# Queries computed between the key steps of cross attention, head attention's row operations moved, and the third tile kept in SBUF

## The diff under test

The stage for the queries is gone; its work is in the opening of cross attention. The first context chunk is loaded first, and ScalarE and VectorE split it; x is normalised and turned ahead of the first key step, and the query matmuls stand behind the fourth of the eight key steps. Only the compact queries go to DRAM (1 MB); each unit's load spreads them by four transfers into tiles that were zeroed once, each transfer into 32 partitions. W_K and W_V are loaded as context chunks come in.

Reductions of head attention move from the turning phase to the value phase; row maximum, shift, exponentials and row sums each move one or two steps on. The third tile's attended rows aren't stored and reloaded but are turned from SBUF in the next stage. The three bias rows, x and the stored tiles are loaded before the weight slabs, and the slabs come in another order (0 and 4 after the last reduction but ahead of 3 and 5 to 8).

```diff
         kT_hi = sb("kT_hi", [P, 2, SP_], F32R)
         kT_lo = sb("kT_lo", [P, 2, SP_], F32R)
+        qbd = sb("qbd", [P, 2, 2, 2, P], F32R)
         vv = sb("vv", [P, ST, 4, 2, 64], F32R)
-        qbd = sb("qbd", [P, 2, 2, 2, P], F32R)
...
+        first = nc.sbuf_base - 4 * (512 * ST + 4 * SP_ + 1024 * 2)
+        size = 4 * KD * D
...
+        def early(n, name, dt=F32):
+            return nc.alloc_sbuf_tensor_at("q_" + name, [P, 4, 512], dt, offset=first + size * n)
+        xn, wq_raw = early(0, "xn"), early(1, "wq_raw")
+        wq_lo, wq_hi = early(1, "wq_lo", F32R), early(2, "wq_hi", F32R)
+        xnT_hi, xnT_lo = early(3, "xnT_hi", F32R), early(4, "xnT_lo", F32R)
+        q_hi, q_lo = early(5, "q_hi", F32R), early(6, "q_lo", F32R)
...
@@ -329,7 +190,11 @@
                 sp.dma_start(c_raw[:, :, chunk(c)], a["ctxT"][NCH * b + c]).then_inc(c_loaded[c], 16)
 
             def load_queries(u, h):
-                sp.dma_start(f32(qbd[:, h].rearrange("p x g n -> p (x g n)")), a["qbd_dram"][u]).then_inc(qbd_loaded[h], 16)
+                sp.wait_ge(q_stored[h], 32)
+                for i in range(4):
+                    r = slice(32 * i, 32 * i + 32)
+                    sp.dma_start(f32(qbd[r, h].rearrange("p x g n -> p (x g) n")[:, :, 64 * (i % 2):64 * (i % 2) + 64]),
+                                 a["q_dram"][h, r, :, L * (u // 2):L * (u // 2) + L]).then_inc(qbd_loaded[h], 16)
 
             def load_slab(t, w):
...
@@ -345,7 +210,9 @@
             def load_x(t):
                 if t:
                     sp.wait_ge(x1_stored, 16 * t)
+                    sp.wait_ge(w01_done, 2 * t)
                 sp.dma_start(x1[:], a["x"][P * t:P * t + P]).then_inc(xt_loaded, 16)
+                sp.dma_start(row, a["rows"][0:1]).then_inc(row_loaded, 16)
 
             def store_on(t):
...
-            sp.wait_ge(zero_done, 1)
-            sp.dma_start(row[32:33, :], a["rows"][0:1]).then_inc(row_loaded, 16)
+            load_chunk(0, 0)
+            sp.dma_start(xn[:], a["x"].rearrange("(t p) d -> p t d", p=P)).then_inc(qx_loaded, 16)
+            sp.dma_start(wkv_raw[:, :, 0:D], a["w_qkv"][1]).then_inc(wkv_loaded[0], 16)
+            sp.dma_start(ident[:], a["identity"]).then_inc(ident_loaded, 16)
+            sp.dma_start(wq_raw[:], a["w_qkv"][0]).then_inc(qw_loaded, 16)
+            sp.dma_start(bk[:], a["b_K"]).then_inc(bk_loaded, 16)
+            sp.dma_start(bq[:], a["b_Q"]).then_inc(bq_loaded, 16)
+            load_chunk(0, 1)
+            load_chunk(0, 2)
+            sp.dma_start(wkv_raw[:, :, D:], a["w_qkv"][2]).then_inc(wkv_loaded[1], 16)
+            load_chunk(0, 3)
+            sp.dma_start(bv[:], a["b_V"]).then_inc(bv_loaded, 16)
+            sp.wait_ge(zeros_done, 1)
+            for h in range(2):
+                sp.wait_ge(q_lo_done, 2 * h + 2)
+                for x, part in enumerate((q_hi, q_lo)):
+                    sp.dma_start(a["q_dram"][h, :, 2 * x:2 * x + 2], f32(part[:, 2 * h:2 * h + 2])).then_inc(q_stored[h], 16)
+            sp.wait_ge(q_stored[1], 32)
+            for h in range(2):
+                load_queries(h, h)
             sp.dma_start(small["lam4"][:], a["lambdas"].partition_broadcast(P)).then_inc(small_loaded, 16)
             sp.dma_start(small["cols1"][:], a["ln1"]).then_inc(small_loaded, 16)
             for b in range(B):
                 unit(b, 0)
                 unit(b, 1)
             sp.wait_ge(v_full, B * 14)
-            for s in (1, 2, 3, 4):
-                sp.dma_start(keep["slabs"][s], a["slabs"][s]).then_inc(keep["w_loaded"][s], 16)
+            for r, line in enumerate(keep["rows"]):
+                if r == 0:
+                    sp.wait_ge(w01_done, 2 * (TT - 1))
+                sp.dma_start(line, a["rows"][r:r + 1]).then_inc(keep["row_loaded"], 16)
             sp.wait_ge(x1_stored, 16 * (TT - 1))
             sp.dma_start(x1[:], a["x"][P * (TT - 1):]).then_inc(keep["x_loaded"], 16)
+            sp.dma_start(keep["x1_in"], a["x1_dram"].rearrange("(t p) d -> p t d", p=P)).then_inc(keep["tiles_loaded"], 16)
+            sp.wait_ge(on_stored, 16 * (TT - 2))
+            sp.dma_start(keep["on_in"], a["on_dram"].rearrange("(t p) d -> p t d", p=P)).then_inc(keep["tiles_loaded"], 16)
+            for s in (1, 2):
+                sp.dma_start(keep["slabs"][s], a["slabs"][s]).then_inc(keep["w_loaded"][s], 16)
             sp.wait_ge(red_done, 24 * (TT - 1))
-            sp.dma_start(slab[:], a["slabs"][0].rearrange("p k n -> p (k n)")).then_inc(keep["w_loaded"][0], 16)
-            store_on(TT - 2)
-            for s in (5, 6):
-                sp.dma_start(keep["slabs"][s], a["slabs"][s]).then_inc(keep["w_loaded"][s], 16)
-            sp.dma_start(keep["x1_in"], a["x1_dram"].rearrange("(t p) d -> p t d", p=P)).then_inc(keep["tiles_loaded"], 16)
-            sp.wait_ge(on_stored, 16 * (TT - 1))
-            sp.dma_start(keep["on_in"], a["on_dram"].rearrange("(t p) d -> p t d", p=P)).then_inc(keep["tiles_loaded"], 16)
-            for s in (7, 8):
-                sp.dma_start(keep["slabs"][s], a["slabs"][s]).then_inc(keep["w_loaded"][s], 16)
+            for s in (0, 4, 3, 5, 6, 7, 8):
+                place = slab[:].rearrange("p (k n) -> p k n", k=KD) if s == 0 else keep["slabs"][s]
+                sp.dma_start(place, a["slabs"][s]).then_inc(keep["w_loaded"][s], 16)
...
+            for c in range(1, NCH):
                 split(0, c)
+            pool.wait_ge(bv_loaded, 16)
             for b in range(B):
...
+                    if b == 0 and h == 0 and n == 0:
+                        pe.wait_ge(wkv_lo_done, 1)
                     if h == 0 and m == 0:
...
 
+                if (b, h, v) == (0, 0, 0):
+                    pe.wait_ge(wkv_lo_done, 2)
...
+                    if k == 0:
+                        pe.wait_ge(xn_done, t + 1)
+                    ins = nc.tensor.transpose(ps[:, 4 + k, P * t:P * t + P], xn[:, t, P * k:P * k + P], ident[:])
+                ins.then_inc(tr_full, 1)
             for n in range(8):
                 for half in range(2):
                     keys(0, 0, n, half)
+                if n == 3:
+                    pe.wait_ge(wq_lo_done, 1)
+                    pe.wait_ge(xT_lo_done, KD)
+                    for G in range(KD):
+                        for k in range(KD):
+                            ins = mm3(nc, ps[:, 4 + G], wq_hi[:, k, P * G:P * G + P], wq_lo[:, k, P * G:P * G + P],
+                                      xnT_hi[:, k], xnT_lo[:, k], k == 0, k == KD - 1)
+                        ins.then_inc(q_full, 1)
             for b in range(B):
...
                     values(b, h, v)
-                    if v == 1 and h == 1 and old is not None:
+                    if v == 2 and h == 1 and old is not None:
...
                             root(TT - 2)
 
-            for n in range(8):
+            act.wait_ge(ones_done, 1)
+            nc.scalar.activation(q_std[:], ones[:, 0:TT], ACT.Sqrt)
+            act.wait_ge(c_loaded[0], 16)
+            nc.scalar.copy(c_hi[:, :, chunk(0)], c_raw[:, :, chunk(0)]).then_inc(split_hi, 1)
+            act.wait_ge(wkv_loaded[0], 16)
+            nc.scalar.copy(wkv_hi[:, :, 0:D], wkv_raw[:, :, 0:D]).then_inc(wkv_hi_done, 1)
+            act.wait_ge(q_step, 3)
+            nc.scalar.activation(q_std[:], q_veps[:], ACT.Sqrt).then_inc(q_std_done, 1)
+            act.wait_ge(qw_loaded, 16)
+            nc.scalar.mul(wq_hi[:], wq_raw[:], scale).then_inc(wq_hi_done, 1)
+            act.wait_ge(bk_loaded, 16)
+            for m in range(KD):
+                act.wait_ge(tr_full, m + 1)
+                nc.scalar.copy(xnT_hi[:, m], ps[:, 4 + m]).then_inc(xT_hi_done, 1)
+            for n in range(4):
+                keys(0, 0, n)
+            act.wait_ge(bqs_done, 1)
+            for G in range(KD):
+                act.wait_ge(q_full, G + 1)
+                nc.scalar.activation(q_hi[:, G], ps[:, 4 + G], ACT.Identity, bias=bqs[:, G:G + 1]).then_inc(q_hi_done, 1)
+            act.wait_ge(wkv_loaded[1], 16)
+            nc.scalar.copy(wkv_hi[:, :, D:], wkv_raw[:, :, D:]).then_inc(wkv_hi_done, 1)
...
@@ -943,24 +871,24 @@
 
             def behind_values(b, h, v):
                 t = tile_in(b)
-                if t and h == 0 and v < 3:
-                    reduce(t - 1, 21 + v)
+                if t and h == 0 and v < 4:
+                    reduce(t - 1, 20 + v)
                 if t and h == 0 and v == 5:
                     mean_square(t - 1)
                 t = tile_at(b)
                 if t is None:
                     return
-                if h == 0 and v in (0, 1, 3, 4, 6):
-                    reduce(t, (0, 1, None, 2, 3, None, 4)[v])
-                if h == 1:
-                    if v == 0:
-                        less_max(t)
-                    if v == 2:
-                        row_sum(t)
-                    if b == B - 1 and v in (4, 5, 6):
-                        reduce(t, 12 + v)
-                    if b == B - 1 and v == 6:
```

(156 more changed lines are left out.)

45 lines of the change are left out of this document (28 added, 17 removed).

## The computation

```python
x = x + cross_attention(layernorm(x), ctx_1024)        # x 8 x 64 x 512, ctx 8 x 1601 x 512, 16 heads of 32
x = x + attention_and_feed_forward(layernorm(x))       # att: softmax over heads within a token, rmsnorm, Wo; then 512 -> 2048 -> 512
x = x + experts(layernorm(x))                          # 32 experts, 6 per token, and a shared one

# cross attention
Q = (x_q @ W_Q + b_Q); K = (x_k @ W_K + b_K); V = (x_k @ W_V + b_V)      # 16 heads each
attn = softmax(Q @ K.T / sqrt(32)); out = (attn @ V) @ W_O + b_O
# attention of the second stage, per token: 32 x 32 scores between heads
att = softmax(nan_to_num(q @ k.T))
att2 = att[first halves] - lam * att[second halves]
out = rmsnorm(att2 @ v) * (1 - LAMBDA_INIT) @ Wo.T + bo
```

## Baseline

| what | before |
|---|---|
| median of 3 runs | 1602.88 us (1597.31 to 1603.54) |
| profiled execution, own time | 1600.43 us |
| its span | 1598.5 us |
| granted TensorE clock, mean | 0.967 |
| TensorE busy | 1474.9 us, 92% |
| VectorE, ScalarE, GpSimd busy | 849.6, 556.0, 589.4 us |
| HBM read, written | 158.36 MB, 22.02 MB |

### Its profile

One profiled execution on the slowest core, in us unless ns is written; L12 is line 12 of the kernel. 1 busy time (PEld: TensorE's weight loads), 2 busy tenths in 40 slices (PEclk: granted clock), 3 DMA queues, 4 the chain that ended last, 5 costly groups with the idle time before them and its releaser, 6 DMA issues. The chain is left out here.

```text
span 1598.5 us, 23726 instructions
## 1 busy us (share of the span) xinstructions
PE 1474.9 (92%) x8826; PEld 1188.6 (74%) x8826; DVE 849.6 (53%) x2171; ACT 556.0 (35%) x1035; POOL 589.4 (37%) x281
## 2 busy tenths in 40 slices
PE   3399999999999999999999999859998989999994
PEld 3389999989898998898998899735665645555552
DVE  6245455545467664458674458746811534444442
ACT  4033533434533534534534435312211103222231
POOL 5510501401544930635840626415600023434442
PEclk9699999999999999999999999979999899999997
DMA  2500201202200201300211300270001569999998
GB/s 107 202 8 21 70 7 46 78 7 85 92 8 21 76 34 68 115 3 6 97 34 47 109 27 1 112 283 1 1 1 35 221 246 306 336 334 334 343 337 288
DMA packets 58063, 181.67 MB, mean 114 GB/s; under 512 B 6130, under 2 KB 23026, under 8 KB 47860
## 3 DMA queue, kind: packets, MB, share of 16 engines
q1 hardware_dynamic: 47796, 156.28, 27.0%
q0 software_dynamic: 10176, 24.12, 6.2%
HBM read 158.36 MB, written 22.02 MB: 113 GB/s over the span
## 5 line engine op out<-in xcount | busy, mean ns | idle before, releaser
L65 PE MATMUL ps_x<-wkv_hi,c_hi 128*128 128x256 f32 (+1 forms) x832 | 241.8, 291 | 0.0
L67 PE MATMUL ps_x<-wkv_hi,c_lo 128*128 128x256 f32 (+1 forms) x832 | 234.9, 282 | 0.0
L66 PE MATMUL ps_x<-wkv_lo,c_hi 128*128 128x256 f32 (+1 forms) x832 | 234.8, 282 | 0.0
L65 PE MATMUL ps_x<-c_hi,wkv_hi 128*128 128x402 f32 x512 | 195.7, 382 | 36.0 <-POOL c_lo L415 36.0
L412 POOL TENSOR_TENSOR c_hi<-c_raw,ones 128x1608 fp32r<-128x1608 f32 x32 | 91.9, 2873 | 344.8 <-DMA c_raw<-ctxT 344.8
L841 DVE TENSOR_TENSOR pT<-ps_x,pT 128x512 fp32r<-128x512 f32 (+1 forms) x224 | 145.1, 648 | 135.1 <-ACT pT L711 132.5
L711 ACT CAST pT<-ps_x 128x512 fp32r<-128x512 f32 (+1 forms) x224 | 124.7, 557 | 180.3 <-PE ps_x L581 177.2
L67 PE MATMUL ps_x<-c_hi,wkv_lo 128*128 128x402 f32 x512 | 177.7, 347 | 0.0
L66 PE MATMUL ps_x<-c_lo,wkv_hi 128*128 128x402 f32 x512 | 177.4, 347 | 0.0
L65 PEld LDWEIGHTS ps_x<-wkv_hi,c_hi 128*128 128x128 f32 (+1 forms) x832 | 154.1, 185 | 17.1 <-issue 17.1
L692 ACT CAST vv<-ps_x 128x512 fp32r<-128x512 f32 (+1 forms) x112 | 62.1, 555 | 282.0 <-PE ps_x L67 282.0
(11 more groups left out here) (311 smaller groups left out, 2685.9 us busy)
## 6 DMA issues: line engine op xcount, KB each, us to landing
e_w_gu<-w_gu SPq DMA_DIRECT2D x49, 1024.0 KB
c_raw<-ctxT SPq DMA_DIRECT2D x32, 804.0 KB
e_w_dn<-w_dn SPq DMA_DIRECT2D x48, 512.0 KB, 5.7
x_tok<-slabs SPq DMA_DIRECT2D x13, 1024.0 KB, 4.8
spare<-slabs SPq DMA_DIRECT2D x8, 1024.0 KB, 8.2
qbd_dram<-qbd_all SPq DMA_DIRECT2D x2, 2048.0 KB
qbd<-qbd_dram SPq DMA_DIRECT2D x16, 256.0 KB
h_late<-slabs SPq DMA_DIRECT2D x4, 1024.0 KB, 15.7
```

The source lines that it names most:

```text
L65: nc.tensor.matmul(out, a_hi, b_hi, start=start, stop=False)
L66: nc.tensor.matmul(out, a_hi, b_lo, start=False, stop=False)
L67: return nc.tensor.matmul(out, a_lo, b_hi, start=False, stop=stop)
```

## A guess before measuring

The prediction took TensorE, busy 92% of the span, to bound the kernel. Its terms 34 + 10 + 4 = 48 us gave 1602.88 - 48 = 1555 us, 8 times in 10 within 1545 to 1567.

## Timing with the edit

Change in run time: -4.0%.

The changed kernel takes 1536.1 us (median of 4 runs, 1535.12 to 1538.13) against 1600.87 for the kernel before (4 runs): 64.8 us less, a ratio of 0.9602, 95% interval [0.9579, 0.9625]. The forecast was 1555, with a range of 1545 to 1567: faster was right, the amount too small and outside the range.

A forecast was written before the change was run, and what follows sets the result against it.

The forecast's parts named there:

- the start: From first query matmul to first values: TensorE's 32.26 us wait goes, first keys at 23, values near 55, 34 us earlier.
- the waits for later splits: Key steps at the opening of cross attention: stalls for later context splits, 36.0 - 32.3 = 3.7 us, would be hidden.
- moving reductions into the value phase can win 3 or 4 us there, no more: Opening of a weighing: TensorE waits for VectorE's low part only 5.6 us in all; the sum counts 4 us.
- The seam: Last head's first matmul: its 13.30 us wait for a row queued behind weights shrinks, 10 us back, everything behind shifts along.
- The strongest way to the other side: Four small query loads per half come late, each of 14 units waits 4.2 us: 59 us, about 1614; slower 0.03.
- the prediction's opening sentence: Whole kernel: TensorE is the bound, busy 92% of the span, nearly all its idle time in two places the change touches.

## Review

### Why the prediction was right in direction and 19 us short

**The main cause of the measured outcome is the start.** Of 62.3 us between the two spans (first to last instruction of one profiled execution each), 36.5 are won by the first copy of values out of PSUM (91.97 us before, 55.51 after). The prediction had 34 for it. Before, TensorE stood 32.26 us between its last query matmul and its first key step, while VectorE spread the queries, 4 MB were stored, a barrier passed, and a context chunk was loaded and split. Putting queries ahead of keys again in the changed kernel, and holding the keys for the stored queries, brought back 8.8 us at that point; loading the first unit's context only then brought back 11.4 more. The other 36.5 - 8.8 - 11.4 = 16.2 us are a difference, not a run of its own. The trace of the kernel before shows what fills them (start, duration, engine, line, operation, and in brackets the idle time before it):

```profile
25.91 19.12 DVE L210 TENSOR_TENSOR qbd_all<-qf,qbd_all 32x512 fp32r<-32x512 f32 x16 [0.87 <-ACT qbd_all L176]
53.01 0.66 SPq L329 DMA_DIRECT2D c_raw<-ctxT  x1
61.22 3.57 POOL L415 TENSOR_TENSOR c_lo<-c_raw,c_hi 128x1608 fp32r<-128x1608 f32 x1
```

From the last query matmul to the first chunk's issue it is 20.4 us here (32.59 to 53.01): the spreading runs on to 45.03, and the second half of the large store and the barrier take 8.0 more. With the compact store and the late chunk it was 5.5 (32.47 to 37.95), 15 us less. The compact store is 2 MB by the trace (four transfers of 512 KB), not the 1 MB that the description of the change gives. The rest, about 1 us, is a balance: GpSimd split the first chunk in the kernel before, so that the first key step came 11.8 us after the chunk's issue and not 8.6, and the key steps behind it were 2.1 us shorter. The forecast for the start came near through two errors of opposite sign: it put the first keys at 23, and they came at 18.75; and it took the waits for later splits as hidden, while one of 2.31 us stayed.

**What failed is the step that bounded the middle: "moving reductions into the value phase can win 3 or 4 us there, no more", with nothing else in cross attention.** Cross attention gained 18.6 us between the first copy of values and its end. The step read only the waits booked at the opening of a weighing (5.6 us), and the larger term was no wait at all: the matmul of zeros that opens each weighing went from 32 rows to 128, a line of the full diff that neither its excerpt nor the prediction shows. With 32 rows put back alone, the changed kernel took 1548.33 us, 12.2 more; with 128 rows alone, the kernel before took 1590.63, 10.2 less. The rows show it, from one start to the next: 0.27, 0.42 and 0.59 us before an opening of 32 rows, behind it, and over the four weighing matmuls that follow; 0.18, 0.23 and 0.47 with one of 128, though the latter multiplies four times as much; TensorE's neighbours there all use 128 rows. The traces have a second change of height that costs time: a matmul of 128 rows and 256 columns is followed after 0.21 us where the next one has 64 rows and after 0.12 where it has 128 (medians over 52 and 624 places, in the kernel before as in the kernel after), while a matmul of 65 rows brings no such delay (0.18 us behind one of 128 rows and 402 columns, as for 128 rows). One place in the kernel before:

```profile
91.54 0.28 PE L66 MATMUL ps_x<-wkv_lo,c_hi 128*128 128x256 f32 x1
91.66 0.28 PE L67 MATMUL ps_x<-wkv_hi,c_lo 128*128 128x256 f32 x1
91.87 0.46 PE L65 MATMUL ps_x<-kT_hi,qbd 64*128 64x402 f32 x2
```

The Trainium skill, page TensorEngine Tiling (Array Packing), section Tiling Modes, says: "Changing tiling mode (not just tile) drains the TensorE"; by that rule a short matmul among tall ones pays on both sides, and the traces agree, with 0.40 us per opening. What goes on inside the engine is not shown: the weight load of the 32-row opening starts together with its matmul (289.94 us), that of the 128-row one 0.18 us ahead of it (250.75 and 250.93), and no run tells a drain from a weight load that cannot run ahead. That the height carries the price is shown by the two runs that change it.

The height was tied to the memory plan: the bias row lay in the zero tile's 33rd partition, so only 32 rows of it were free of other data. Moving that row, which looked like tidying, made the tall opening possible.

**The moved row operations were under-sized.** The forecast had 4 us. With them put back alone the changed kernel took 1544.79 us, 8.7 more, 6.7 by the spans. Waits of TensorE for VectorE's low half of the turned probabilities went from 8.9 to 13.4 us; 1.1 of these 4.5 us are at the openings, which the forecast had looked at, and 3.4 at the weighings themselves, which it left out. The rest lies in slower stretches behind such waits. In the kernel before, units 7, 11 and 15 have the same two waits of 0.7 to 0.8 us each. In units 11 and 15, without a fall of the clock, the changed kernel's lead (the time by which it is ahead at the same point) grew by 2.1 and 2.2 us; in unit 7, where a stretch at 1.2 GHz follows, it grew by 3.6; in the other units by about 0.8. Unit 7 in windows of the kernel before (start:end, length, busy us of PE, PEld, DVE, ACT and POOL, then TensorE's granted clock, the DMA share and GB/s):

```profile
500.00:506.50 6.50, 5.02 (x34) 4.41 (x32) 6.40 (x13) 1.60 (x4) 0.00 (x0) 1.00 0.00 0
506.60:509.90 3.30, 3.30 (x18) 3.30 (x17) 1.06 (x2) 0.00 (x0) 0.00 (x0) 0.50 0.00 0
```

TensorE had been busy 5.02 of 6.50 us before the clock fell, with two waits of 0.75 and 0.72 us, and was fully busy at half clock after.

**The seam was right.** The forecast was 10 us, from a wait of 13.30 us for a bias row queued behind weights; the first product of the last head came 9.9 us earlier beyond the lead that was there. With the rows loaded late again, that wait was 13.3 us and the kernel took 1547.66, 11.6 more. That everything behind would shift by as much was nearly right: 65.0 us of lead at that product, 62.3 at the end. Nearly all of the 2.7 us is lost in one place, where the lead falls from 64.8 to 62.2 us (at 1068 and 1078 us of the changed kernel): TensorE waits longer for the last tile's normalised rows, 3.38 us after and 2.23 before, and then has a stretch at half clock from 1072.0 to 1075.4 us that the kernel before does not have there. Why that wait grew was not tried. The waits for normalised rows, before and after (total, times, longest):

```profile
PE ps_h L1468 <- DVE h_cn L1348: 2.2, 1, 2.2
PE ps_h L1430 <- DVE h_cn L1311: 4.6, 2, 3.4
```

**The strongest way to the other side did not come.** The four small query loads per half were feared to hold each unit; no wait for them is booked in the trace after. Units without head attention take 56.3 us (unit 2 to 3: 111.18 to 167.44) against 57.0 before, and 57.1 in the changed kernel with the 32-row opening put back: the difference is the opening's height, and the loads cost nothing.

In sum, by the traces: 36.5 at the start, about 12 from the opening's height, about 6 to 7 from the row operations, 9.9 at the seam, less 2.7 behind it, are 62 to 63 us, and 62.3 were measured between the spans. Keeping the third tile in SBUF was not undone alone; the sum leaves about a microsecond at most for it. The forecast of 48 lacked the 12 of the opening, 3 of the row operations and 2.5 of the start, and had the seam without its loss. Of the 19 us, 2 are no error of the mechanism: the forecast started from 1602.88, the median of three runs, and with the fourth it is 1600.87. And the prediction's opening sentence, that nearly all of TensorE's idle time lies in the start and the seam, does not hold by the profile before: of 1598.5 - 1474.9 = 123.6 us idle, the two waits of 32.26 and 13.30 us are 45.6.

### What to carry to other kernels

A change of the rows of one small matmul can be a change of time: look at start-to-start times on both sides of it, not at waits, since what the short matmul cost here was booked as busy time and not as a wait. Read every line of a diff for what it does to the busiest engine's instruction forms, even where it comes along with a move in memory; an edit worth 0.4 us that runs 32 times outweighed the moved row operations, which stand in the change's name. And where a stage ends in a store, a barrier and a load, the store with the work that prepares it and the barrier, the late load, and the order are prices of their own; here they were about 16, 11 and 9 us.

### What the runs showed of the hardware that was not expected

A matmul of 32 rows and 512 columns between matmuls of 128 rows cost 0.40 us more than one of 128 rows and 512 columns in the same place, in three parts: about 0.09 us before it, 0.19 behind it and 0.12 at the weighings that follow. This held in all eight traces, two with 32 rows and six with 128: by the medians over the 32 openings, 0.28, 0.42 and 0.58 to 0.59 us against 0.18 to 0.19, 0.23 and 0.47 to 0.48. A matmul of 64 rows behind one of 128 came 0.09 us later than one of 128 did, and one of 65 rows did not.

Waits of TensorE shorter than a microsecond were followed by stretches at half the granted clock in unit 7 of the kernel before and units 11 and 15 of that kernel with the tall opening (busy 5.02 of 6.50, 2.52 of 4.00 and 4.32 of 5.80 us before the fall), and not in every unit with such waits: the kernel before has the same two waits in units 11 and 15, and its clock did not fall there. Where they fall differs between kernels whose instructions there are nearly the same, so a difference of a microsecond or two between such kernels is not yet the price of their edit.
